# All low parts of the head stage's weight chunks on VectorE, the layer norm's chain split between two engines, one earlier load, two swapped buffers

## The chip, the cores and the metric
The kernel runs on the 8 cores of one Trainium2 chip, one launch, no exchange between the cores. Each core has TensorE (PE), VectorE (DVE), ScalarE (ACT), GpSimd (POOL) and SyncE (SP, which issues most DMAs). The metric is the device time of the slowest core in microseconds.

## What is computed
One pre-norm transformer layer in float32 on 4 sequences of 512 tokens, width 1024, 32 heads of 32:

```python
def attn(x):                       # causal in blocks of the sequence
    q, k, v = (split_heads(x @ W.T + b) for W, b in ((Wq, bq), (Wk, bk), (Wv, bv)))
    att = softmax(where(causal, q @ k.T / sqrt(32), -inf))
    return merge_heads(att @ v) @ Wo.T + bo
def ffn(x):                        # weights looked up: 4-bit codes, or 8-bit ones
    y_l, y_h = x @ dequant(qweight, lut4, 4).T, x @ dequant(qweight, lut8, 8).T
    return where(norm(x) > 64, y_h, y_l) + bias
x = x + attn(layernorm(x))
x = x + ffn(layernorm(x))
```

The 8-bit branch is a guarded program at the very end, entered only if a token's norm is over 64.

## The kernel before
Two cores share a sequence; each has 2 of its 4 token tiles of 128 as its own and computes keys and values for all 4. Products are made to float32 accuracy from pairs: ScalarE rounds a tile to a high part (fp32r), another engine subtracts it from the original to get the low part, and TensorE makes three products (high x high, high x low, low x high).

**Chunks.** The weights of the projections come in 32 chunks of 128x1024 (512 KB each): 0 and 1 are Q and K of head group 0, 2 to 9 are V, 10 to 23 are Q and K of groups 1 to 7, 24 to 31 are the output projection (`WO_CHUNK` = 24). `F_CHUNK` = 32 to 39 are the looked-up weights of the last layer, which are built on chip. `SLOT_CHUNK` = 14 is the first chunk that is split within the heads. For chunk n, SP loads it (`load_w`), ACT makes the high part (`split_hi`), POOL or DVE the low one (`split_lo`; its instruction is line 405 on either engine); `by_vector(n)` says which. Before, POOL makes those of chunks 0, 1, 12, 14, 16, 18, 20, 22, 24, 26 and 28, DVE all others. The pairs of high and low parts sit in a ring of 3 buffers; from chunk 24 on the ring has 7: three as before, then the space of `qk_parts`, two quarters of `xT_hi`, and the space of the first stack. A buffer is entered only when its old content is spent: `qk_parts` when all of its stacks have been copied, `xT_hi` when the last projection has read it.

**Stages.** First the normalization of 4 token tiles (`x_statistics`, POOL's six-step chain `rstd`, `x_normalize`), transposes (line 1218), projections Q and K of group 0 (lines 1130), then V (line 1227), then Q and K of group 1. Then the loop over 37 slots, one head per slot for 32 of them. In slot s TensorE makes the scores of head s+1 (lines 1148 to 1151), turns the row maxima of head s (line 1192), makes 12 steps of the projections in two halves (line 1130; there are none left from slot 23 on), the attention product of a pair in every second slot (line 1179), turns the pair's or group's output (1197, 1202), makes the transposed scores (1162 to 1165), and from slot 25 on steps of the output projection (line 1266) from the table `early`. Against that DVE takes the row maxima (842, 843), makes two operations per slot of the 4-bit lookup (`look_up`: masks at 870 and 879, `copy_predicated` at 857), the softmax division (974, 979), the low parts of attention outputs (986), of weight chunks (405) and of Q and K (832). POOL negates the maxima (two tiny operations, 569 and 571), makes half of the table leaves (556), and in every fourth slot one chunk's low part. ACT makes the high parts (664), leaves (690), exponentials (766) and copies out of PSUM. SP has one queue in order: loads of chunks, `stack(g)` (12 DMAs, line 452) and the residual (`load_late`).

**The end.** After the slots: the output projection's remaining steps, `x1_statistics` (residual, statistics), the chain on POOL, `x1_normalize`, transposes `turn_x1` (1333), high and low parts of x1 (782, 1019), and the last layer (`last_step`, line 1266) for own tile 0 and then tile 1, 8 steps each of six matmuls.

Everything within an engine runs in written order; between engines there are semaphores.

## Time and profile before

| | us |
|---|---|
| median of 3 runs | 308.57 (306.79 to 309.29) |
| the profiled execution | 307.09 |
| its slowest core, first to last instruction (span) | 305.2 |
| spans of the eight cores | 299.9 to 305.2 |
| TensorE busy on the slowest core | 260.4 (85%) |
| VectorE | 233.4 (76%) |
| ScalarE | 158.2 (52%) |
| GpSimd | 145.3 (48%) |

All rows are of the slowest core, 7. Times within the trace count from the first instruction of the core. A row of the timeline is: start, duration, engine, line, operation, output and inputs, shape, count, and in brackets the engine's idle time before it with what ended that idle time. "Busy" of TensorE is the time from a matmul's start to its modelled end.

### The profile page before, as it was taken

How to read it: one execution, taken by the hardware profiler on the slowest of the kernel's cores; microseconds unless marked ns; L12 is line 12 of the kernel's file. 1: busy time of each engine (PE TensorE's matmuls, PEld its weight loads, DVE VectorE, ACT ScalarE, POOL GpSimd, SP SyncE). 2: the span in 40 equal slices, each digit the busy share in tenths (PEclk: the TensorE clock that was granted, in tenths of full speed). 3: DMA queues.
4: the chain of work that ended last, by engine and by line, in shares of the span. 5: the costliest groups of instructions: out<-in, count | busy, mean ns of one | idle time of the engine just before them, and what ended most of it. 6: DMA issues, size and time to landing. Idle time of an engine off the chain costs nothing.

```text
span 305.2 us, 4434 instructions; the slowest of 8 cores (299.9 to 305.2 us)
## 1 busy us (share of the span) xinstructions
PE 260.4 (85%) x1593; PEld 207.0 (68%) x1593; DVE 233.4 (76%) x300; ACT 158.2 (52%) x215; POOL 145.3 (48%) x170
## 2 busy tenths in 40 slices
PE   0486999999897899989998999896869878979992
PEld 0376887888786687867776878774646656757781
DVE  1568589989479988798799888969994769577621
ACT  1224643451863468854964787459435573281500
POOL 3656453660555664718185647372945480045100
PEclk9999999999999999999999999999787799999997
DMA  6889477202506427225356251623586034000832
GB/s 144 167 204 347 126 138 172 84 5 78 140 22 158 112 59 156 90 66 131 108 131 163 69 134 34 170 53 93 133 256 228 1 65 72 2 0 0 104 108 73
DMA packets 16826, 33.55 MB, mean 110 GB/s; under 512 B 7808, under 2 KB 7808, under 8 KB 16800
## 3 DMA queue, kind: packets, MB, share of 16 engines
q1 hardware_dynamic: 16064, 31.02, 39.3%
q0 software_dynamic: 736, 2.20, 4.9%
q8 instruction: 15, 0.25, 0.4%
q14 instruction: 11, 0.09, 0.1%
HBM read 22.72 MB, written 1.05 MB: 78 GB/s over the span
## 4 chain that ended last, share of the span: by engine, by line
PE 48%; DVE 15%; issue 9%; ACT 8%; POOL 8%; DMA 5%; SPq 5%; ACTq 0%; DVEq 0%; POOLq 0%
PE k_ps L1130 10%; SPq L452 5%; PE score_ps L1266 5%; PE score_ps L1227 4%; PE st_ps L1227 4%; DVE look L857 3%; PE q_ps L1130 3%; DMA ffn_w<-x 3%; PE q_ps L1266 2%; PE pv_ps L1179 2%; PE k_ps L1266 2%; PE st_ps L1162 2%; PE q_ps L1227 2%; PE pv_ps L1227 2%; PE tr_ps L1227 2%
## 5 line engine op out<-in xcount | busy, mean ns | idle before, releaser
L569 POOL TENSOR_SCALAR max_cols<-row_max 128x2 fp32r<-128x2 f32 x32 | 27.7, 864 | 65.0 <-DVE row_max L843 64.9
L556 POOL TENSOR_SCALAR look<-masks,lut_diff,lut 128x1024 f32<-128x1024 uint16 x23 | 41.7, 1815 | 31.1 <-DVE masks L879 23.8
L857 DVE COPY_PREDICATED ffn_w<-masks,look 128x1024 int32<-128x1024 uint16 x24 | 40.5, 1687 | 0.6
L857 DVE COPY_PREDICATED look<-masks,look 128x1024 int32<-128x1024 uint16 x24 | 33.3, 1386 | 4.6 <-POOL look L556 4.6
L690 ACT ACTIVATE look<-masks,lut,lut_diff 128x1024 f32<-128x1024 uint16 x22 | 27.3, 1239 | 9.2 <-DVE ffn_w L857 9.1
L766 ACT ACTIVATE probs<-st_ps 128x768 f32<-128x768 f32 x32 | 25.9, 811 | 11.0 <-PE st_ps L1165 10.6
L1130 PE MATMUL k_ps<-xT_hi,w_hi 128*128 128x512 f32 (+1 forms) x72 | 28.4, 395 | 1.3 <-POOL w_lo L405 1.3
L1130 PE MATMUL k_ps<-xT_hi,w_lo 128*128 128x512 f32 (+1 forms) x72 | 26.6, 370 | 0.0
L1130 PE MATMUL k_ps<-xT_lo,w_hi 128*128 128x512 f32 (+1 forms) x72 | 26.6, 369 | 0.0
L870 DVE TENSOR_TENSOR masks<-words,places 128x1024 uint16<-128x1024 uint16 x32 | 25.8, 821 | 0.0
L842 DVE TENSOR_REDUCE row_max<-score_ps 128x1 f32<-128x256 f32 x32 | 13.5, 422 | 15.3 <-PE score_ps L1151 15.3
L736 ACT ACTIVATE stack<-tr_ps 4x256 fp32r<-4x256 f32 x32 | 12.1, 377 | 25.3 <-PE tr_ps L1192 25.1
L1179 PE MATMUL pv_ps<-probs,values 128*33 128x256 f32 (+1 forms) x256 | 23.9, 329 | 1.3 <-ACT probs L766 1.3
L1130 PE MATMUL q_ps<-xT_hi,w_hi 128*128 128x256 f32 x64 | 20.8, 325 | 2.2 <-DVE xT_lo L827 1.4
L1192 PE MATMUL tr_ps<-identr,max_cols 128*100 128x128 f32 x64 | 12.4, 276 | 11.7 <-POOL max_cols L571 7.2
L843 DVE TENSOR_REDUCE row_max<-score_ps 128x1 f32<-128x512 f32 x32 | 22.0, 687 | 0.0
L664 ACT ACTIVATE w_hi<-w_raw 128x1024 fp32r<-128x1024 f32 x12 | 12.6, 1054 | 17.4 <-DMA w_raw<-w_chunks 12.8
L1162 PE MATMUL st_ps<-stack 100*128 100x128 f32 (+1 forms) x128 | 21.6, 292 | 0.0
L1179 PEld LDWEIGHTS pv_ps<-probs,values 128*33 128x33 f32 x256 | 13.4, 111 | 11.2 <-issue 2.2
L1130 PE MATMUL q_ps<-xT_lo,w_hi 128*128 128x256 f32 x64 | 18.9, 295 | 0.0
L1130 PE MATMUL q_ps<-xT_hi,w_lo 128*128 128x256 f32 x64 | 18.8, 294 | 0.0
L1192 PEld LDWEIGHTS tr_ps<-identr,max_cols 128*100 128x100 f32 x64 | 8.4, 172 | 15.0 <-issue 6.9
(270 smaller groups left out, 722.6 us busy)
## 6 DMA issues: line engine op xcount, KB each, us to landing
stack<-qk_parts SPq DMA_DIRECT2D x96, 96.0 KB, 2.2
w_raw<-w_chunks SPq DMA_DIRECT2D x14, 512.0 KB, 6.1
early<-w_chunks SPq DMA_DIRECT2D x14, 512.0 KB, 6.6
ffn_w<-x SPq DMA_DIRECT2D x4, 512.0 KB, 5.2
late<-w_chunks SPq DMA_DIRECT2D x4, 512.0 KB, 5.2
late<-x SPq DMA_DIRECT2D x2, 512.0 KB, 9.0
late<-bo POOLq DMA_DIRECT2D x2, 512.0 KB, 5.8
late<-fbias POOLq DMA_DIRECT2D x2, 512.0 KB, 8.4
```

The lines of the kernel that those rows point to most:

```text
L556: pool.tensor_scalar(look_buffer(o, LEAF_TO[j]).bitcast(F32), low_bit[:, :], lut_diff[:, o, j:j + 1], lut[:, o, 2 * j:2 * j + 1], ALU.mult ...
L569: pool.tensor_scalar(hi, row_max[par][:, :], -1.0, None, ALU.mult).then_inc(neg_max_hi, 1)
L690: act.activation(look_buffer(o, LEAF_TO[j]).bitcast(F32), low_bit[:, :], ACT.Identity, bias=lut[:, o, 2 * j:2 * j + 1], scale=lut_diff[:, ...
L766: act.activation(probs[s % PROBS][:, :], st_ps[:, 0:6 * P], ACT.Exp, scale=SCALE)\
L843: dve.tensor_reduce(row_max[par][:, 1:2], score_ps[:, 512:1024], AXIS.X, ALU.max).then_inc(max_done, 1)
L857: dve.copy_predicated(dst, masks[plane][:, :], src).then_inc(dq_done, 1)
L870: dve.tensor_tensor(masks[plane][:, :].rearrange("p (s h) -> p s h", s=SPAN), halves.unsqueeze(1).to_broadcast([P, SPAN, D // SPAN]), plac ...
L1130: return pe.matmul(proj_bank(n % 2)[:, t0:t1], w[:, kt * P:(kt + 1) * P], xt[:, kt, t0:t1], start=start, stop=(i == STEPS - 1 and t1 == (Q ...
L1162: pe.matmul(st_ps[:, at:at + QN - q0], ks[:, tile * P:(tile + 1) * P], qs[:, q0:QN], start=(at % 512 == 0), stop=False)
L1179: mm = pe.matmul(pv_ps[rows, q0:QN], values[:, tile, 2 * pair + place, :], probs[(2 * pair + place) % PROBS][:, at:at + QN - q0], start=(i ...
L1227: mm = pe.matmul(banks[2 * t + half], a[:, kt, tokens], w[:, half * 512:(half + 1) * 512], start=(kt == 0 and part == 0), stop=(kt == KT - ...
L1266: mm = pe.matmul(banks[OUT_BANKS[2 * t + half]], a[:, kt, tokens], w[:, half * 512:(half + 1) * 512], start=(kt == 0 and part == 0), stop= ...
```

## The change
- `by_vector`: only chunks 0 and 12 stay with POOL. Chunk 1 and the eight chunks 14, 16, ... 28 go to VectorE, in the slots in which POOL made them, behind the two look-ups of the slot.
- The normalization's chain: POOL only raises to the power -1/2 (`power`); the sum before it and the Newton step behind it are four small VectorE operations (`halve`, `rstd`) instead of five of POOL's. In the first stage tile 0 is normalized before the statistics of tile 1, ScalarE takes tile 0's copies before chunk 0, and the low part of chunk 1 comes on VectorE right behind the last `x_normalize`.
- Loads: chunk 27 is issued together with 26 in slot 22 (before: slot 24), and 28 to 31 each one step (two slots) earlier in SP's order.
- Buffers: chunks 27 and 28 (and 34, 35) take the quarters of `xT_hi`, chunks 29 and 36 the space of `qk_parts`.
- The output projection for tile 0 in slots 25 to 31 is laid out in halves of three matmuls, in the middle and at the end of slots.
- The end: the order of the last output step, `turn_x1`, the last layer's steps and the low parts changes; tile 0 is normalized before any last-layer chunk is split, and three more chunks' low parts come between tile 0's and tile 1's statistics.

```diff
 def by_vector(n):
-    return V_CHUNK <= n < SLOT_CHUNK - 2 or n >= WO_CHUNK + RING + 2 or n > V_CHUNK and n % 2 == 1
+    return n not in (0, SLOT_CHUNK - 2)
...
-        w_hi += [w_parts[:, 0], xT_pairs[0], xT_pairs[2], w_stack[:, 0]]
-        w_lo += [w_parts[:, 1], xT_pairs[1], xT_pairs[3], w_stack[:, 1]]
+        w_hi += [xT_pairs[0], xT_pairs[2], w_parts[:, 0], w_stack[:, 0]]
+        w_lo += [xT_pairs[1], xT_pairs[3], w_parts[:, 1], w_stack[:, 1]]
...
-                if s % 2 == 0 and WO_CHUNK + 3 <= n < F_CHUNK + 1:
-                    load_w(n - 1)
+                if s % 2 == 0 and WO_CHUNK + 3 <= n:
+                    if n == WO_CHUNK + 3:
+                        load_w(n - 1)
+                    load_w(n)
...
+            def power(t, number):
+                pool.wait_ge(sum_done, number + 1)
+                pool.tensor_tensor(ln_rs[:, 1, t:t + 1], ln_rs[:, 0, t:t + 1], neg_half[:, 0:1], ALU.pow)\
+                    .then_inc(power_done, 1)
...
-            for t in range(TILES):
-                if t == OWN:
-                    pool.wait_ge(xn_done, OWN)
-                    split_lo(pool, 0)
-                pool.wait_ge(stats_done, t + 1)
-                rstd(ln_mv[:, t:t + 1, 1], [ln_rs[:, i, t:t + 1] for i in range(4)])
-            pool.wait_ge(xn_done, TILES)
-            split_lo(pool, 1)
+            power(0, 0)
+            power(1, 1)
+            pool.wait_ge(xn_done, OWN)
+            split_lo(pool, 0)
+            power(2, 2)
+            power(3, 3)
...
-            split_hi(0)
             for t in range(TILES):
                 for half in range(2):
                     x_hi(t, half, banks[X_BANKS[t] + half])
-                if t == 1:
-                    split_hi(1)
+                if t < 2:
+                    split_hi(t)
...
-            for n in range(F_CHUNK, F_CHUNK + 5):
+            for n in range(F_CHUNK, F_CHUNK + 3):
                 split_hi(n)
             x1_hi(0)
-            for n in range(F_CHUNK + 5, F_CHUNK + 7):
+            for n in range(F_CHUNK + 3, F_CHUNK + 7):
                 split_hi(n)
...
+            def halve(t, number):
+                dve.wait_ge(stats_done, number + 1)
+                dve.tensor_scalar(ln_rs[:, 0, t:t + 1], ln_mv[:, t, 1:2], EPS, None, ALU.add).then_inc(sum_done, 1)
+                step(dve.tensor_scalar(ln_rs[:, 2, t:t + 1], ln_mv[:, t, 1:2], EPS, -0.5, ALU.add, ALU.mult))
+
+            def rstd(t, number):
+                v = [ln_rs[:, i, t:t + 1] for i in range(4)]
+                dve.wait_ge(power_done, number + 1)
+                step(dve.tensor_scalar(v[0], v[2], v[1], v[1], ALU.mult, ALU.mult))
+                step(dve.tensor_scalar(v[3], v[0], 1.5, v[1], ALU.add, ALU.mult))
...
             x_statistics(0)
+            x_normalize(0)
             x_statistics(1)
-            x_normalize(0)
             x_normalize(1)
...
             x_normalize(3)
+            split_lo(dve, 1)
             x_lows(2)
...
             x1_statistics(0)
+            x1_normalize(0)
             split_lo(dve, F_CHUNK)
-            split_lo(dve, F_CHUNK + 1)
-            x1_normalize(0)
-            split_lo(dve, F_CHUNK + 2)
             x1_lo(0)
+            for n in range(F_CHUNK + 1, F_CHUNK + 5):
+                split_lo(dve, n)
             x1_statistics(1)
-            split_lo(dve, F_CHUNK + 3)
-            split_lo(dve, F_CHUNK + 4)
+            split_lo(dve, F_CHUNK + 5)
             x1_normalize(1)
-            split_lo(dve, F_CHUNK + 5)
             split_lo(dve, F_CHUNK + 6)
             x1_lo(1)
...
-            early = {HEADS - 7: [(0, 0)], HEADS - 6: [(1, 0)], HEADS - 5: [(2, 0)], HEADS - 3: [(3, 0)],
-                     HEADS - 1: [(4, 0)], HEADS: [(0, 1)], HEADS + 1: [(5, 0), (1, 1)],
+            middle_half = {HEADS - 7: (0, 0), HEADS - 5: (1, 1), HEADS - 3: (3, 0), HEADS - 1: (4, 0)}
+            last_half = {HEADS - 7: (0, 1), HEADS - 6: (1, 0), HEADS - 5: (2, 0), HEADS - 4: (2, 1),
+                         HEADS - 3: (3, 1), HEADS - 1: (4, 1)}
+            early = {HEADS: [(0, 1)], HEADS + 1: [(5, 0), (1, 1)],
                      HEADS + 3: [(2, 1), (6, 0)], HEADS + 4: [(3, 1)]}
...
-            for kt in range(4, KT):
+            for kt in range(4, KT - 1):
                 output_step(kt, 1)
...
             turn_x1(0)
+            output_step(KT - 1, 1)
             pe.wait_ge(x_lo_done, 2 * (TILES + 1))
-            for kt in range(KT - 3):
+            for kt in range(KT - 2):
                 last_step(kt, 0)
             turn_x1(1)
-            last_step(KT - 3, 0)
             last_step(KT - 2, 0)
```

## Rows read from the trace of the kernel before
**Rows 1.** Busy time per stretch: start:end, length, engines (instructions), granted clock, DMA, GB/s.
```profile
0.00:26.75 26.75, 10.97 (x56) 9.73 (x57) 13.90 (x24) 8.40 (x13) 14.75 (x41) 1.00 0.79 193
32.70:77.60 44.90, 44.85 (x192) 35.56 (x191) 40.93 (x37) 19.75 (x19) 20.39 (x9) 1.00 0.41 100
88.90:211.00 122.10, 112.31 (x832) 88.90 (x832) 106.82 (x146) 79.34 (x115) 66.84 (x68) 1.00 0.45 108
211.00:252.00 41.00, 32.95 (x211) 24.38 (x208) 31.51 (x39) 23.44 (x33) 25.50 (x24) 0.83 0.48 132
```
**Rows 2.** Waits from 88 to 252: who waited for whom, us, times, longest.
```profile
PE tr_ps L1192 <- POOL max_cols L571: 7.2, 6, 1.9
PE tr_ps L1197 <- ACT stack L736: 4.1, 6, 1.1
...
DVE row_max L842 <- PE score_ps L1151: 15.3, 9, 3.4
```
**Rows 3.** Timeline of the first stage, columns as told above.
```profile
7.97 0.57 POOL L547 TENSOR_TENSOR ln_rs<-ln_rs,neg_half 128x1 f32<-128x1 f32 x1
...
10.47 0.76 DVE L821 TENSOR_SCALAR ffn_w<-ffn_w,ln_mv,ln_rs 128x1024 f32<-128x1024 f32 x1
13.09 0.81 DVE L821 TENSOR_SCALAR ffn_w<-ffn_w,ln_mv,ln_rs 128x1024 f32<-128x1024 f32 x1 [1.86 <-POOL ln_rs L551]
...
24.33 2.36 POOL L405 TENSOR_TENSOR w_lo<-w_raw,w_hi 128x1024 fp32r<-128x1024 f32 x1 [0.93 <-DVE ffn_w L821]
...
26.75 0.39 PE L1130 MATMUL k_ps<-xT_hi,w_hi 128*128 128x256 f32 x1 [1.35 <-POOL w_lo L405]
```
**Rows 4.** Timeline in the heads: GpSimd's and VectorE's low parts, and what ran beside.
```profile
99.12 2.38 POOL L405 TENSOR_TENSOR w_lo<-w_raw,w_hi 128x1024 fp32r<-128x1024 f32 x1
99.28 3.41 DVE L857 COPY_PREDICATED look<-masks,spare 128x1024 int32<-128x1024 uint16 x1
...
103.51 1.35 DVE L857 COPY_PREDICATED look<-masks,look 128x1024 int32<-128x1024 uint16 x1
103.67 1.22 POOL L569 TENSOR_SCALAR max_cols<-row_max 128x2 fp32r<-128x2 f32 x1 [2.17 <-DVE row_max L843]
106.37 0.36 PE L1192 MATMUL tr_ps<-identr,max_cols 128*100 128x128 f32 x2 [0.76 <-POOL max_cols L571]
108.76 1.22 DVE L405 TENSOR_TENSOR w_lo<-w_raw,w_hi 128x1024 fp32r<-128x1024 f32 x1
...
166.81 0.36 PE L1192 MATMUL tr_ps<-identr,max_cols 128*100 128x128 f32 x2 [1.15 <-POOL max_cols L571]
...
240.32 2.88 DVE L857 COPY_PREDICATED ffn_w<-masks,look 128x1024 int32<-128x1024 uint16 x1
```
**Rows 5.** Timeline from 206 to 229: SP's issues, chunk 27's high part, TensorE's waits.
```profile
211.60 7.35 SPq L452 DMA_DIRECT2D stack<-qk_parts  x12
...
224.65 1.06 ACT L664 ACTIVATE w_parts<-late 128x1024 fp32r<-128x1024 f32 x1 [4.46 <-DMA late<-w_chunks]
226.07 0.36 PE L1192 MATMUL tr_ps<-identr,max_cols 128*100 128x128 f32 x2 [1.86 <-POOL max_cols L571]
227.28 0.69 PE L1197 MATMUL tr_ps<-ident,pair_out 128*128 128x128 f32 x2 [0.85 <-ACT stack L736]
```
**Rows 6.** Busy time per stretch, as rows 1, of 4 us each.
```profile
216.00:220.00 4.00, 4.00 (x19) 2.95 (x19) 3.97 (x7) 2.24 (x3) 3.92 (x4) 0.57 0.67 160
228.00:232.00 4.00, 4.00 (x15) 3.31 (x15) 1.94 (x4) 0.81 (x1) 3.04 (x2) 0.50 1.08 360
240.00:244.00 4.00, 4.00 (x19) 3.06 (x18) 3.24 (x4) 1.44 (x2) 2.03 (x1) 0.57 0.01 2
```
**Rows 7.** Timeline of the end: the second normalization and TensorE's three waits.
```profile
270.94 1.18 DVE L821 TENSOR_SCALAR look<-late,ln_mv,ln_rs 128x1024 f32<-128x1024 f32 x1 [0.64 <-POOL ln_rs L551]
...
272.18 1.09 PE L1333 MATMUL st_ps<-ident,look 128*128 128x128 f32 x8 [0.49 <-DVE look L821]
...
274.85 0.50 PE L1266 MATMUL q_ps<-w_hi,x1T 128*128 128x512 f32 x1 [1.57 <-DVE x1T L1019]
...
281.33 1.18 DVE L821 TENSOR_SCALAR look<-late,ln_mv,ln_rs 128x1024 f32<-128x1024 f32 x1 [1.55 <-POOL ln_rs L551]
...
282.57 0.66 PE L1333 MATMUL pv_ps<-ident,look 128*128 128x128 f32 x4 [0.54 <-DVE look L821]
```
**Rows 8.** Spans and clocks of two of the eight cores.
```profile
core 4: 299.9 us, clock 0.983
core 7: 305.2 us, clock 0.972
```
**Rows 9.** Timeline: a small VectorE operation, and a VectorE low part beside a GpSimd leaf.
```profile
45.82 2.35 POOL L556 TENSOR_SCALAR spare<-masks,lut_diff,lut 128x1024 f32<-128x1024 uint16 x1
...
47.17 2.06 DVE L405 TENSOR_TENSOR w_lo<-early,w_hi 128x1024 fp32r<-128x1024 f32 x1
...
108.02 0.17 DVE L974 RECIPROCAL inv_sum<-tr_ps 128x4 f32<-128x4 f32 x1
```

More of the change, by code:

```diff
@@ L321, in build @@
         stats_done = sem("stats_done")
+        sum_done = sem("sum_done")
+        power_done = sem("power_done")
         rstd_chain = sem("rstd_chain")
-        rstd_done = sem("rstd_done")
         xn_done = sem("xn_done")
@@ L536, in _ @@
         def _(pool):
-            chain = [0]
-            def rstd(var, v):
-                def step(instruction):
-                    chain[0] += 1
-                    instruction.then_inc(rstd_chain, 1)
-                    pool.wait_ge(rstd_chain, chain[0])
-                step(pool.tensor_scalar(v[0], var, EPS, None, ALU.add))
-                step(pool.tensor_tensor(v[1], v[0], neg_half[0:var.shape[0], 0:var.shape[1]], ALU.pow))
-                step(pool.tensor_tensor(v[2], v[1], v[1], ALU.mult))
-                step(pool.tensor_tensor(v[2], v[2], v[0], ALU.mult))
-                step(pool.tensor_scalar(v[2], v[2], -0.5, 1.5, ALU.mult, ALU.add))
-                pool.tensor_tensor(v[3], v[1], v[2], ALU.mult).then_inc(rstd_done, 1)
+            def power(t, number):
+                pool.wait_ge(sum_done, number + 1)
+                pool.tensor_tensor(ln_rs[:, 1, t:t + 1], ln_rs[:, 0, t:t + 1], neg_half[:, 0:1], ALU.pow)\
+                    .then_inc(power_done, 1)
             def leaf(o, j):
@@ L636, in _ @@
             for t in range(OWN):
-                pool.wait_ge(stats_done, TILES + t + 1)
-                rstd(ln_mv[:, t:t + 1, 1], [ln_rs[:, i, t:t + 1] for i in range(4)])
+                power(t, TILES + t)
             for t in range(OWN):
@@ L818, in statistics, with step @@
                 dve.bn_aggr(dst, ln_bn[:, :, :].rearrange("p a b -> p (a b)")).then_inc(stats_done, 1)
+            chain = [0]
+            def step(instruction):
+                chain[0] += 1
+                instruction.then_inc(rstd_chain, 1)
+                dve.wait_ge(rstd_chain, chain[0])
+            def halve(t, number):
[7 more added lines that the diff above has]
+                step(dve.tensor_scalar(v[3], v[0], 1.5, v[1], ALU.add, ALU.mult))
             def normalize(dst, src, t):
@@ L916, in x_statistics @@
                 statistics(x_in[t], t, ln_mv[:, t, :])
+                halve(t, t)
             def x_normalize(t):
-                dve.wait_ge(rstd_done, t + 1)
+                rstd(t, t)
                 normalize(x_in[t], x_in[t], t)
@@ L1259, in _, with token_layer @@
             pe.wait_ge(v_copied, 2 * TILES)
-            def token_layer(first_chunk, kt, t, hi_part, lo_part, done):
+            def token_layer(first_chunk, kt, t, hi_part, lo_part, done, halves=range(HALVES)):
                 hi, lo = chunk(first_chunk + kt)
                 tokens = slice(t * P, (t + 1) * P)
-                for half in range(HALVES):
+                for half in halves:
                     for part, (a, w) in enumerate(((hi_part, hi), (hi_part, lo), (lo_part, hi))):
@@ L1289, in output_step, with output_half @@
                     mm.then_inc(out_done, 1)
-            early = {HEADS - 7: [(0, 0)], HEADS - 6: [(1, 0)], HEADS - 5: [(2, 0)], HEADS - 3: [(3, 0)],
-                     HEADS - 1: [(4, 0)], HEADS: [(0, 1)], HEADS + 1: [(5, 0), (1, 1)],
+            def output_half(kt, half):
+                pe.wait_ge(tr_free, turned("group", kt))
+                if kt == 0:
+                    pe.wait_ge(qk_lo_done, 2 * GROUPS)
+                token_layer(WO_CHUNK, kt, 0, attT_hi, attT_lo, None, (half,))
+            middle_half = {HEADS - 7: (0, 0), HEADS - 5: (1, 1), HEADS - 3: (3, 0), HEADS - 1: (4, 0)}
+            last_half = {HEADS - 7: (0, 1), HEADS - 6: (1, 0), HEADS - 5: (2, 0), HEADS - 4: (2, 1),
+                         HEADS - 3: (3, 1), HEADS - 1: (4, 1)}
+            early = {HEADS: [(0, 1)], HEADS + 1: [(5, 0), (1, 1)],
                      HEADS + 3: [(2, 1), (6, 0)], HEADS + 4: [(3, 1)]}
@@ L1307, in _ @@
                     attend((s - 2) // 2)
+                if s in middle_half:
+                    output_half(*middle_half[s])
                 for f in fills[:1]:
@@ L1313, in _ @@
                 steps = until
+                if s in last_half:
+                    output_half(*last_half[s])
                 if s < HEADS + 4:
```

8 lines of the change are left out of this document (4 added, 4 removed).

## The prediction
> **What bounds the kernel.** I read the spans of the cores first [rows 8]: they lie within 5.3 us, and the slowest, core 7, is the one the rows are of. Then the busy time per stage [rows 1]. V's stage (32.7 to 77.6) is TensorE's alone: 44.85 busy of 44.90, so whatever starts it earlier moves it as a whole. The first 26.75 us are different: TensorE is busy 10.97 of them and waits for the normalization. In the heads up to 211 TensorE is busy 112.3 of 122.1 and VectorE 106.8: both are close to full, TensorE sets the pace in most slots, and what it loses is 9.8 us. From 211 to 252 it loses 8.1 of 41.0, and the granted clock averages 0.83.
>
> The waits name who ends TensorE's idle time between 88 and 252 [rows 2]: 7.2 us wait for GpSimd's negated maxima, 4.1 for ScalarE's copy into the stack. GpSimd is no bound; in the timeline it gets the maxima late, because VectorE is late. VectorE in its turn waits 15.3 us for scores in nine places, so it has slack, but not in the same slots.
>
> **The low parts in the heads.** GpSimd's low part takes 2.38 us [rows 4]. At 99.12 it starts, and the `copy_predicated` that VectorE starts at 99.28 takes 3.41 us where the same operation at 103.51 takes 1.35. This repeats beside each of the eight low parts that move: first 3.41, last 2.88 (at 240.32), the stretched operations are 15.4 us longer in sum than the same ones elsewhere. On VectorE one low part costs 1.22 [rows 4], so eight cost 9.8. VectorE's net is -5.6 us, spread evenly, and its order in a slot stays: the low part stands where the stretch ended. Behind it in those slots wait the next maxima, GpSimd's negation and TensorE's turn; they come 0.7 us (5.6 over 8) earlier on the mean and 2.05 - 1.22 = 0.8 earlier in slot 1. TensorE waits just there: 0.76 at 106.37 and 1.15 at 166.81 [rows 4], the two cases before 211 that follow a stretched lookup directly. I book -0.8 and -1.1, so -1.9. The bound on one side is 0 (VectorE was not the last in any other slot), on the other all 5.6.
>
> TensorE needs a chunk's low part two slots after it is made, as it is for the odd chunks now, so nothing is late there. The small operations behind it on GpSimd's queue gain: its negations and leaves no longer queue behind 2.38 us.
>
> Here the Trainium skill has a rule that speaks against the change (SBUF - State Buffer, "SBUF: two separate sides"): GpSimd and VectorE share a pair of ports as an exclusive lock, and a VectorE operation with two SBUF inputs takes it too against a GpSimd operation that reads SBUF. By it the eight new low parts can themselves hold up GpSimd. That the two engines hold each other up in this kind of operation stands in the trace: a VectorE low part beside a leaf took 2.06 instead of 1.22 [rows 9]. It is a rival below.
>
> **The first stage.** Before, tile 0 waits behind tile 1's statistics and each tile behind GpSimd's chain of six, of which the power is 0.57 [rows 3]; tile 1's normalization starts at 13.09 after 1.86 of waiting. After: four small VectorE operations. The nearest row of one is 0.17 [rows 9], 0.2 with its gap, so 0.4 ahead of the power and 0.4 behind, and 0.57 + 0.1 for the power: tile 0 starts 1.5 earlier, tile 1 (statistics 1.5, then 0.4, 0.6 and 0.4 from 9.6) at 12.5, 0.6 earlier, and Q's projection with it. Tiles 2 and 3: their statistics start 0.6 earlier and get 0.8 of small operations more; the fourth normalization starts at about 22.0 instead of 23.44. Behind it GpSimd made chunk 1's low part, from 24.33, 2.36 us, and K started at 26.75 [rows 3]. Now VectorE makes it from 22.8 to 24.0 and K starts at 24.1: -2.65. The low parts of tiles 2 and 3 come behind it, four of about 0.65, done at 26.5; K's second half needs them 2.85 after its start, at 26.95, so they are covered by 0.4 (without that cover the loss is what they are late). V then starts 2.65 earlier, its chunk 2 needs its low part by 30.0 and gets it at about 29.2. V is TensorE-bound, so the whole 2.65 arrives at the heads. Bounds: 1.35 (only TensorE's wait for GpSimd goes) and 3.3 (a core whose tile 1 arrives late gains 1.2 instead of 0.6 there).
>
> **The load of chunk 27 and its buffer.** SP issues it behind the twelve DMAs of the last stack (7.35 us from 211.60), and ScalarE stands 4.46 us before it, to 224.65 [rows 5]. Behind ScalarE's wait are the pair's copy, an exponential and the stack's copy. TensorE waits 1.86 and 0.85 [rows 5] and then runs from about 226.5 to 233.3 at the lower clock: 0.50 in the row from 228 [rows 6], 1.2 instead of 2.4 GHz. After: chunk 27 is issued before the stack, some 5 to 12 us earlier, its buffer is free from slot 23 on, so ScalarE doesn't wait. The next in line is VectorE with GpSimd's negation: of the 1.86 about 0.8 stays, since VectorE there is 1.0 earlier (2.17 of stretch less 1.22) and no more. So -1.9 idle. The low clock followed this gap; TensorE's work of some 3.3 us ran at half speed there, so it cost 3.3. Two more such stretches follow gaps of 1.4 and 1.9 [rows 6] and may shift or stay, so I book only part of it, -1.6. Chunks 28 to 31 come earlier as well; their loads leave SP's queue without a stretch that anyone waits for, and with 512 KB each they land between 219 and 230, ahead of their ScalarE slots.
>
> **Halves.** They change no work; each puts 0.7 us of matmuls (three at 0.23) where TensorE waits for ScalarE's stack copy, in slots 25, 27, 29 and 31. Of these waits (4.1 in six places, two of them before 211) 0.47, 1.14 and 0.47 remain beside the 0.85 already counted. VectorE then is the next bound in slot 29 and leaves -1.0. Middle of the bounds 0 and -2.1.
>
> **The end.** Before: TensorE waits 0.49, 1.57 and 0.54 around the two normalizations [rows 7], VectorE 0.64 and 1.55 for GpSimd's chain. The first normalization starts 2.2 earlier, since the chain of 3.5 us becomes 1.3; TensorE turns tile 0 at 270.1 without a wait, makes the last output step under the copies, and starts the last layer at 272.8, -2.0. But VectorE then has four low parts (1.22 each, less overlap 4.5), statistics of tile 1 (2.8) and 0.4 before chunk 37's low part, which is ready at 281.6, while TensorE wants it at 279.8. It stands 1.9 us, and tile 1's first step comes at 285.7 instead of 286.46. Of the 2.0 only -0.7 stays; bounds +1 (the clock falls after the new gap) and -2.0.
>
> **Sum** for core 7: -2.65 - 1.9 - 1.9 - 1.6 - 1.0 - 0.7 = -9.75. The profiled execution took 307.09, so 297.3; the median of the runs shown is 1.5 above it, so 298.8. I say 299.
>
> **Rivals.**
> 1. *The gains in the heads are hidden (no return of the port, clock stretches stay).* For it: VectorE waited 15.3 us for scores [rows 2], so in many slots its time isn't missed; the low clock also came at 216 and 240 after other gaps [rows 6]. Against it: the waits at 106.37 and 166.81. Then only the start (2.65), the chunk's wait (1.9) and the end (0.7) count, 5.3 in all: 303.3.
> 2. *VectorE's low parts hold up GpSimd* (the rule above). Each of eight would delay a negation or a leaf by up to 0.84, what the leaf cost the low part (2.06 - 1.22) [rows 9]; eight times that is 6.7, against 9.75: 305.5. Against it: the low part stands behind the look-ups, when the slot's negation has mostly been made.
> 3. *Slower.* The place is VectorE's queue in the eight slots: the low parts cost 9.8 on the path, and the stretches don't go, because GpSimd's leaves take their place beside `copy_predicated`. With the start and the chunk's wait gained (4.5), 308.6 + 9.8 - 4.5 = 313.9. It decides if VectorE's net cost exceeds 4.5 + 0.7; the rows say -5.6.
> 4. *The chunk isn't earlier or only moves the wait to chunk 28.* Then 1.9 and 1.6 fall away: 302.3.
> 5. *More than booked:* all low-clock stretches go (rows 6 hold about 6 us of work at half speed): 294.
>
> **Numbers.** Likeliest 0.50 (299, own range 296.5 to 301.5); rivals 1 and 4 together 0.25; rival 2 0.09; rival 3 0.06; rival 5 0.10. A range of 295 to 305 leaves out most of rivals 2, 3 and half of 5, some 0.18. A difference of 1% (3.1 us) is about what a measurement of this kernel can tell from none. Faster by over 1% is below 305.5: 0.50 + 0.25 + half of rival 2 + 0.10, less something for what I haven't seen: 0.82. Within 1%: 0.12. Slower: 0.06.
>
> **What would show each step.** K's first matmul at 24.1 and V's stage shortened by nothing; no VectorE `copy_predicated` over 2.5 us beside a chunk's low part, and 17 or so low parts of 1.22 on VectorE in the heads; no wait of ScalarE for a DMA at chunk 27; granted clock near 1.00 between 224 and 232; a TensorE wait of some 1.9 us before chunk 37's step, and the last layer's first matmul about 2 us nearer to the last output step. Wrong would be: negations of GpSimd that start late behind VectorE's low parts, a new wait at chunk 28 or for K's second half, or a clock stretch in the last layer.

## The result and the profile after

The changed kernel takes 299.28 us (median of 4 runs, 297.86 to 299.58); the kernel before, run on the same chip, 307.68. The ratio is 0.972, 95% interval 0.965 to 0.978. The forecast was 299. In some executions of any of these kernels the cores of a die show a lower granted clock and take some per cent longer; every time, ratio and trace below is of the executions without that.

The profiled execution took 299.58, its slowest core 297.8. That is core 4, whose tile 0 arrived at 7.7 us; core 7 got it at 6.06 as in the rows of before (6.03) and needs 295.7 for 305.2. The rows below are core 7's, unless said otherwise.

Because arrivals differ, I compare stretches between landmarks: the arrival of tile 0 (first statistics), K's first matmul, ScalarE's stack copies of heads 24, 28 and 31 (counted from 0; the expectations call the first the 24th), the last layer's first matmul and its first for own tile 1. Each number is a difference of two start times in the timeline, as a mean over the eight cores. The last column is the time that a core spends at the lower clock between 204 and 252, from the granted clock in windows of 4 us (a mean of 0.57 in one counts as 3.4 us at the lower of the two levels).

| mean of 8 cores, us | arrival to K | to copy 24 | to 28 | to 31 | to last layer | to its tile 1 | sum | low clock |
|---|---|---|---|---|---|---|---|---|
| before | 21.3 | 183.2 | 22.5 | 14.2 | 26.8 | 11.6 | 279.5 | 10.7 |
| after | 19.3 | 181.7 | 19.5 | 13.2 | 24.8 | 13.2 | 271.7 | 6.8 |
| difference | -2.0 | -1.5 | -2.9 | -1.0 | -2.0 | +1.6 | -7.8 | -3.8 |

Stages of core 7 after (columns as [rows 1], the same four stretches):

```profile
0.00:24.97 24.97, 11.00 (x57) 9.66 (x57) 16.09 (x38) 7.20 (x10) 9.98 (x30) 1.00 0.80 190
30.92:75.77 44.85, 44.80 (x192) 35.56 (x191) 40.88 (x37) 19.76 (x19) 20.43 (x9) 1.00 0.36 112
87.06:207.41 120.35, 111.59 (x832) 88.72 (x832) 102.37 (x152) 79.56 (x115) 55.31 (x62) 1.00 0.43 114
207.41:242.60 35.19, 29.14 (x204) 20.63 (x201) 29.84 (x42) 23.59 (x33) 20.99 (x22) 0.91 0.50 136
```

V's stage is as long as it was. In the heads TensorE's busy time is the same (111.6 for 112.3); its idle time falls from 9.8 to 8.8. VectorE, with six more low parts in that stretch (13 for 7), is busy for 4.4 us less (102.4 for 106.8). The last stretch is 5.8 shorter, with a mean clock of 0.91 for 0.83.

Waits of TensorE and VectorE between 87 and 243, answering to [rows 2]:

```profile
DVE row_max L851 <- PE score_ps L1161: 14.6, 11, 3.2
PE tr_ps L1202 <- POOL max_cols L564: 6.3, 5, 2.4
...
PE tr_ps L1207 <- ACT stack L724: 1.2, 2, 0.8
```

The first stage, answering to [rows 3]; it shows one thing that wasn't expected:

```profile
9.10 0.81 DVE L830 TENSOR_SCALAR ffn_w<-ffn_w,ln_mv,ln_rs 128x1024 f32<-128x1024 f32 x1
...
12.84 0.81 DVE L830 TENSOR_SCALAR ffn_w<-ffn_w,ln_mv,ln_rs 128x1024 f32<-128x1024 f32 x1
...
22.30 0.29 POOL L593 TENSOR_SCALAR_AFFINE_SELECT mask_kq<-mask_kq 128x128 bf16<-128x128 bf16 x1
...
22.41 1.38 DVE L830 TENSOR_SCALAR ffn_w<-ffn_w,ln_mv,ln_rs 128x1024 f32<-128x1024 f32 x1
...
24.97 0.39 PE L1140 MATMUL k_ps<-xT_hi,w_hi 128*128 128x256 f32 x1
```

The last normalization takes 1.38 instead of 0.81: GpSimd, which has nothing else left to do there, now writes its masks and constants beside it. In the heads, answering to [rows 4] (slot 1, then the operation that waited 1.15 before):

```profile
97.45 1.34 DVE L866 COPY_PREDICATED look<-masks,spare 128x1024 int32<-128x1024 uint16 x1
98.68 1.21 DVE L406 TENSOR_TENSOR w_lo<-w_raw,w_hi 128x1024 fp32r<-128x1024 f32 x1
...
103.61 0.36 PE L1202 MATMUL tr_ps<-identr,max_cols 128*100 128x128 f32 x2
...
157.65 0.36 PE L1202 MATMUL tr_ps<-identr,max_cols 128*100 128x128 f32 x2 [1.42 <-POOL max_cols L564]
...
163.35 0.37 PE L1202 MATMUL tr_ps<-identr,max_cols 128*100 128x128 f32 x2
```

3.41 us of lookup have become 1.34 plus a low part of 1.21, and the waits of 0.76 and 1.15 are gone. But a new one of 1.42 stands at 157.65, one head ahead of the second. The eight cores tell it apart. The wait of 0.76 before head 3's turn was on all of them and is gone on all. The second was 1.15 before head 15's turn on cores 3 and 7 and about 1.4 before head 14's on the other six; after the change one of about 1.4 before head 14's is left on five cores.

Around chunk 27 and behind it, answering to [rows 5] and [rows 6]:

```profile
216.25 1.06 ACT L653 ACTIVATE xT_hi<-late 128x1024 fp32r<-128x1024 f32 x1
...
218.70 1.19 POOL L562 TENSOR_SCALAR max_cols<-row_max 128x2 fp32r<-128x2 f32 x1 [3.41 <-DVE row_max L852]
219.98 1.26 POOL L564 TENSOR_TENSOR max_cols<-row_max,max_cols 128x2 fp32r<-128x2 f32 x1
...
221.39 0.36 PE L1202 MATMUL tr_ps<-identr,max_cols 128*100 128x128 f32 x2 [0.57 <-POOL max_cols L564]
...
238.28 0.36 PE L1202 MATMUL tr_ps<-identr,max_cols 128*100 128x128 f32 x2 [2.44 <-POOL max_cols L564]
```
```profile
216.00:220.00 4.00, 4.00 (x25) 2.75 (x22) 3.97 (x6) 2.06 (x4) 1.21 (x2) 0.58 0.64 148
...
228.00:232.00 4.00, 3.40 (x23) 2.36 (x22) 2.78 (x7) 3.56 (x5) 0.78 (x2) 1.00 0.06 24
...
240.00:244.00 4.00, 4.00 (x24) 2.13 (x24) 3.54 (x4) 1.19 (x3) 2.37 (x3) 0.59 0.98 147
```

ScalarE doesn't wait for the chunk (on no core), TensorE waits 0.57 instead of 1.86, and of three stretches at the low clock the middle one is gone. The 0.57 is not the rule: it stands on cores 5, 6 and 7. Cores 0 to 3 still wait 1.85 before the same turn, head 27's, as core 0 does here, and core 4 waits 2.77 one head earlier.

```profile
221.32 0.57 PE L1202 MATMUL tr_ps<-identr,max_cols 128*100 128x128 f32 x2 [1.85 <-POOL max_cols L564]
```

The longest wait left in the heads, 2.44 before head 31's turn (about that on all cores), was 1.48 on core 7 before (1.46 to 2.19 on the eight). The end, answering to [rows 7]:

```profile
263.33 0.50 PE L1276 MATMUL q_ps<-w_hi,x1T 128*128 128x512 f32 x1 [0.17 <-DVE x1T L1031]
...
272.16 0.96 PE L1276 MATMUL q_ps<-w_stack,x1T 128*128 128x512 f32 x3 [1.59 <-DVE w_stack L406]
```

The new wait before chunk 37's step is 1.59 us; it is 1.6 on every core.

### The profile page after: what moved, and what is told of

Its sections match the earlier page's. It is cut to its first block, busy times and chain, and to the rows that moved or that the text cites. A ratio compares the mean times of both kernels' runs of the same rounds, so it can differ in the third digit from the quotient of the medians.

```text
span 297.8 us, 4437 instructions; the slowest of 8 cores (292.9 to 297.8 us)
## 1 busy us (share of the span) xinstructions
PE 258.0 (87%) x1593; PEld 204.6 (69%) x1593; DVE 232.5 (78%) x333; ACT 158.4 (53%) x215; POOL 117.8 (40%) x131
## 4 chain that ended last, share of the span: by engine, by line
PE 57%; DVE 18%; ACT 8%; issue 7%; POOL 6%; DMA 2%; DVEq 0%; POOLq 0%; ACTq 0%
PE k_ps L1140 12%; PE score_ps L1276 6%; PE pv_ps L1189 5%; PE score_ps L1237 4%; PE st_ps L1237 4%; PE q_ps L1140 3%; DVE look L866 3%; PE st_ps L1172 2%; DMA ffn_w<-x 2%; PE q_ps L1276 2%; PE tr_ps L1217 2%; DVE ln_bn L803 2%; ACT ffn_w L686 2%; PE tr_ps L1202 2%; POOL max_cols L564 2%
## 5 line engine op out<-in xcount | busy, mean ns | idle before, releaser
L562 POOL TENSOR_SCALAR max_cols<-row_max 128x2 fp32r<-128x2 f32 x32 | 27.1, 847 | 75.1 <-DVE row_max L852 75.1
L549 POOL TENSOR_SCALAR look<-masks,lut_diff,lut 128x1024 f32<-128x1024 uint16 x23 | 43.1, 1877 | 33.2 <-DVE masks L888 25.8
L866 DVE COPY_PREDICATED ffn_w<-masks,look 128x1024 int32<-128x1024 uint16 x24 | 35.1, 1463 | 0.6
L879 DVE TENSOR_TENSOR masks<-words,places 128x1024 uint16<-128x1024 uint16 x32 | 26.6, 847 | 0.0
L1189 PE MATMUL pv_ps<-probs,values 128*33 128x256 f32 (+1 forms) x256 | 25.2, 341 | 1.4 <-ACT probs L754 1.3
L724 ACT ACTIVATE stack<-tr_ps 4x256 fp32r<-4x256 f32 x32 | 12.1, 377 | 25.0 <-PE tr_ps L1202 24.8
L1189 PEld LDWEIGHTS pv_ps<-probs,values 128*33 128x33 f32 x256 | 13.8, 114 | 12.0 <-issue 3.1
L543 POOL TENSOR_TENSOR ln_rs<-ln_rs,neg_half 128x1 f32<-128x1 f32 x6 | 3.4, 559 | 41.0 <-DVE ln_rs L818 41.0
L1172 PEld LDWEIGHTS st_ps<-stack 100*128 100x128 f32 x128 | 18.1, 199 | 1.2 <-issue 1.2
L1140 PE MATMUL q_ps<-xT_lo,w_hi 128*128 128x256 f32 x64 | 18.8, 293 | 0.0
```

Source lines behind the costliest of these rows:

```text
L549: pool.tensor_scalar(look_buffer(o, LEAF_TO[j]).bitcast(F32), low_bit[:, :], lut_diff[:, o, j:j + 1], lut[:, o, 2 * j:2 * j + 1], ALU.mult ...
L562: pool.tensor_scalar(hi, row_max[par][:, :], -1.0, None, ALU.mult).then_inc(neg_max_hi, 1)
L866: dve.copy_predicated(dst, masks[plane][:, :], src).then_inc(dq_done, 1)
L879: dve.tensor_tensor(masks[plane][:, :].rearrange("p (s h) -> p s h", s=SPAN), halves.unsqueeze(1).to_broadcast([P, SPAN, D // SPAN]), plac ...
L1140: return pe.matmul(proj_bank(n % 2)[:, t0:t1], w[:, kt * P:(kt + 1) * P], xt[:, kt, t0:t1], start=start, stop=(i == STEPS - 1 and t1 == (Q ...
L1172: pe.matmul(st_ps[:, at:at + QN - q0], ks[:, tile * P:(tile + 1) * P], qs[:, q0:QN], start=(at % 512 == 0), stop=False)
```

## The experiments

The runs take one part back, do one part alone, or add or move one thing. "Against" is the sum column of the landmarks against the changed kernel (271.7), or against before (279.5) for the two kernels built on it. It is of one execution. The mean span of the eight cores over all executions (three to nine of a run) gives the same differences within 0.6 us, except for run 12: there it is 0.0, and not -0.9.

| run | median us | ratio to before (95%) | to K | to copy 24 | to 28 | to 31 | against | low clock |
|---|---|---|---|---|---|---|---|---|
| 1 low parts back | 302.80 | 0.983 (0.979 to 0.986) | 19.3 | 183.2 | 21.7 | 13.7 | +4.2 | 11.5 |
| 2 before, only low parts | 306.07 | 0.994 (0.991 to 0.998) | 21.4 | 181.9 | 21.5 | 14.0 | -2.3 | 10.7 |
| 3 two inputs added | 303.17 | 0.985 (0.982 to 0.988) | 19.4 | 183.3 | 21.1 | 13.9 | +4.0 | 11.1 |
| 4 one input added | 300.93 | 0.976 (0.972 to 0.980) | 19.4 | 182.1 | 20.7 | 13.4 | +1.8 | 7.2 |
| 5 old loads, buffers | 302.00 | 0.983 (0.978 to 0.988) | 19.2 | 181.8 | 20.7 | 13.2 | +1.0 | 9.4 |
| 6 old steps | 300.36 | 0.978 (0.971 to 0.984) | 19.1 | 181.9 | 19.9 | 14.3 | +1.4 | 8.9 |
| 7 old start | 301.12 | 0.979 (0.975 to 0.984) | 21.5 | 181.7 | 19.6 | 13.1 | +2.1 | 6.4 |
| 8 both ends edited | 298.05 | 0.968 (0.965 to 0.971) | 18.5 | 181.7 | 19.7 | 13.2 | -1.0 | 8.1 |
| 9 only three low parts back | 302.29 | 0.979 (0.969 to 0.989) | 19.4 | 181.6 | 22.0 | 13.7 | +3.1 | 11.5 |
| 10 before, only loads, buffers | 306.94 | 0.995 (0.992 to 0.999) | 21.7 | 183.1 | 22.3 | 14.0 | +0.1 | 11.5 |
| 11 negation on VectorE | 302.71 | 0.982 (0.974 to 0.989) | 18.8 | 186.0 | 20.0 | 12.2 | +2.8 | 6.4 |
| 12 the same, last four heads | 299.62 | 0.971 (0.968 to 0.974) | 18.9 | 182.7 | 19.8 | 11.9 | -0.9 | 3.4 |

The medians of the kernel before lay between 307.6 and 308.8 from one batch to another, so times of different batches are compared by their ratios.

**1. The low parts back to GpSimd.**

```diff
-    return n not in (0, SLOT_CHUNK - 2)
+    return n not in (0, SLOT_CHUNK - 2) and not (SLOT_CHUNK <= n <= WO_CHUNK + 4 and n % 2 == 0)
```

> The changed kernel with the low parts of the eight chunks 14, 16, ... 28 given back to GpSimd; all else as changed. Theory (a two-input GpSimd subtraction holds VectorE's copy_predicated up for its whole length, and the row maxima behind it): copy_predicated of 3.3 to 3.6 us beside the low parts again, TensorE's waits of 0.7 to 1.9 us for max_cols back, the stretch to the 24th stack copy longer by about 1.9 us, and some 1.5 to 2 us more after it (chunks 24, 26, 28): about 302.8 us. Rival A (the heads are limited elsewhere, all of the gain is from the load, the buffers and the output steps): 299.3, the 24th stack copy where it was. Rival B (the parts only work together, without the low parts the clock falls three times again): 305 to 307.

Measured 302.80. Timeline of this run on core 7, slot 1 and slot 25:

```profile
95.41 2.39 POOL L406 TENSOR_TENSOR w_lo<-w_raw,w_hi 128x1024 fp32r<-128x1024 f32 x1
...
95.56 3.42 DVE L866 COPY_PREDICATED look<-masks,spare 128x1024 int32<-128x1024 uint16 x1
...
99.96 1.21 POOL L562 TENSOR_SCALAR max_cols<-row_max 128x2 fp32r<-128x2 f32 x1 [2.17 <-DVE row_max L852]
...
102.65 0.36 PE L1202 MATMUL tr_ps<-identr,max_cols 128*100 128x128 f32 x2 [0.77 <-POOL max_cols L564]
...
216.09 2.37 POOL L406 TENSOR_TENSOR w_lo<-late,w_hi 128x1024 fp32r<-128x1024 f32 x1
...
216.12 3.55 DVE L866 COPY_PREDICATED look<-masks,spare 128x1024 int32<-128x1024 uint16 x1
...
223.29 0.36 PE L1202 MATMUL tr_ps<-identr,max_cols 128*100 128x128 f32 x2 [1.86 <-POOL max_cols L564]
```

The stretches, the wait of 0.77 in slot 1 and a wait of 1.86 behind slot 25 are back, this last one with chunk 27 loaded early. Of the 1.5 us up to copy 24, 0.9 come at copy 3, behind slot 1. GpSimd's negation there starts after 2.17 us of idle time, when VectorE's maxima are done: it is VectorE's lookup that was late, and not GpSimd's queue behind its own low part. Rival A falls. Of rival B the first half comes true, the time at the low clock is 11.5 us instead of 6.8, but not its 305 us.

**2. The low parts alone, on the kernel before** (its `by_vector` with the chunks 14 to 28 added).

> The kernel before with only the low parts of chunks 14, 16, ... 28 moved to VectorE. Theory: the 24th stack copy comes 1.9 us earlier, the stretches at the low clock stay with the load of chunk 27 and the order of steps, so the time falls from 307.7 to about 305.5. Rival A: no change, 307.7. Rival B (the low parts are what triggers the low clock): 300 to 302.

306.07, 0.6 above the theory. Up to copy 24 it takes 1.3 less (181.9 for 183.2), not 1.9; behind it 1.1 comes, and ScalarE still waits for the DMA at chunk 27 (4.24 us on core 5).

**3 and 4. GpSimd gets other work in the same slots.** Nothing depends on the private tile.

```diff
+                if n is not None and SLOT_CHUNK <= n <= WO_CHUNK + 4 and n % 2 == 0:
+                    for i in range(4):
+                        ...
+                        pool.tensor_tensor(own_room[:, :], own_room[:, :], own_room[:, :], ALU.subtract)...
```

Run 4 has `pool.tensor_scalar(own_room, own_room, 1.0, 0.0, ALU.mult, ALU.add)` in its place.

> The changed kernel, with a GpSimd subtraction of a private tile from itself, four pieces of 128x256 (together the size of one low part, two inputs from SBUF), added in each of the eight slots in which GpSimd made low parts before. No result depends on it. Theory (the two inputs hold VectorE up): VectorE's copy_predicated beside them takes 2.5 to 3.5 us instead of 1.35, and the time rises by 2 to 3.5 us to about 302. Rival (what cost time was the row maxima waiting behind GpSimd's own work): VectorE's rows stay at 1.35, the time rises by 1 to 2 us all the same, and as much in the next run with one input.

> As the run before, but the four pieces are a multiplication and addition of constants with one input from SBUF, the form of GpSimd's leaves. Theory: VectorE's copy_predicated stays at 1.35 us beside them and the time within 0.5 us of 299.3. Rival (GpSimd's time alone delays the maxima): the same rise of 1 to 2 us as with two inputs.

303.17 and 300.93. The pieces by the tile's view (min/median/max in ns), run 3 on core 1 and then run 4 on core 2, and VectorE's low part in slot 1 of each:

```profile
L627 POOL TENSOR_TENSOR own_room<-own_room x32: 609/644/2939, 98.3 to 240.2; 128x256 f32<-128x256 f32 x32
...
100.00 1.62 DVE L408 TENSOR_TENSOR w_lo<-w_raw,w_hi 128x1024 fp32r<-128x1024 f32 x1
```
```profile
L627 POOL TENSOR_SCALAR own_room<-own_room x32: 403/410/2504, 97.8 to 238.0; 128x256 f32<-128x256 f32 x32
...
99.29 1.42 DVE L408 TENSOR_TENSOR w_lo<-w_raw,w_hi 128x1024 fp32r<-128x1024 f32 x1
```

Here I was wrong in two ways. With four pieces no lookup beside them took over 1.81 us: VectorE waits for at most the piece that is running (1.62 - 1.22 = 0.40, within one piece of 0.64). And one input holds VectorE as two do, by its own shorter length (1.42 - 1.22 = 0.20, piece 0.41); so run 4 costs 1.8 and not under 0.5. The pieces wait as well, up to 2.9 us for one of 0.61. So both forms, each reading SBUF, held these VectorE instructions, and how long one piece is sets how long. What the rise of 4.0 and 1.8 is made of isn't separated. In slot 1 of run 4 GpSimd is idle for 0.3 us before head 3's negation, so only VectorE's holds move that one; in run 3 the negation follows the last piece without idle time, and both may count. The rival, GpSimd's time by itself, is not ruled out there.

**5. The old loads and buffers in the changed kernel.**

> The changed kernel with SP's old order of loads (chunk 27 alone in slot 24, 28 to 31 two slots later) and the old pairs of buffers for chunks 27, 28 and 29. Theory (chunk 27's late arrival holds ScalarE up, with it the maxima and the stack copies): ScalarE waits some 4 us for the DMA of chunk 27 again, TensorE waits 1.9 us behind it and then runs at the low clock around 228 to 232, the stretch from the 24th to the 28th stack copy 3 to 3.5 us longer: about 302.7 us. Rival A (with VectorE no longer held up there is slack enough for the late chunk): 299.3 to 299.8. Rival B (the chunk's place is worth only the wait, the clock falls elsewhere anyway): 301.2.

302.00, which is 2.7 above the changed kernel and near the theory, but +1.0 on the mean core of the profiled execution (+1.4 by the mean spans of all three): the loss is uneven, and the metric takes the slowest core. Core 2, the slowest:

```profile
221.06 1.06 ACT L651 ACTIVATE w_parts<-late 128x1024 fp32r<-128x1024 f32 x1 [5.22 <-DMA late<-w_chunks]
...
220.95 0.57 PE L1200 MATMUL tr_ps<-identr,max_cols 128*100 128x128 f32 x2 [1.85 <-POOL max_cols L562]
```

ScalarE waits for the DMA on all cores, 1.2 to 5.2 us. On the four cores with 1.2 to 3.3 the stretch from copy 24 to 28 takes 18.8 to 21.3, on the four with 4.6 to 5.2 it takes 20.3 to 22.3. TensorE's wait of 1.85 is put down to the maxima, not to the chunk, and the changed kernel has the same wait on cores 0 to 3. Rival A falls by the time; of the theory the stretch of 3 to 3.5 us is not there, the mean is 1.1.

**6. The old steps.** `early` as before, the two tables of halves empty.

> The changed kernel with the output projection's steps for tile 0 in slots 25 to 31 whole, at the ends of slots, as before. Theory: what the halves fill is worth about 1.0 us: 300.3 us, the difference between the 24th and the 31st stack copy. Rival A (TensorE has the same work in the same slots, so nothing): 299.3. Rival B (the halves are what keeps the clock up): three low stretches per core again, 302 or more.

300.36, +1.4 by the landmarks, 1.1 of it between copies 28 and 31. The theory had 1.0. Of TensorE's waits for the stack copy two come back on core 7:

```profile
211.73 0.44 PE L1207 MATMUL tr_ps<-ident,pair_out 128*128 128x128 f32 x2 [0.47 <-ACT stack L724]
...
222.32 0.44 PE L1207 MATMUL tr_ps<-ident,pair_out 128*128 128x128 f32 x2 [0.47 <-ACT stack L724]
```

**7. The old start.** The whole chain and chunk 1's low part on GpSimd again, tile 1's statistics ahead of tile 0's normalization.

> The changed kernel with the first stage as before: the whole chain of six steps on GpSimd, chunk 1's low part on GpSimd, the statistics of tile 1 ahead of the normalization of tile 0; the end keeps its new order. Theory: K's first matmul 1.8 us later against the arrival of tile 0, and all of it at the end: 301.1 us. Rival A (hidden behind the loads of V's chunks): 299.3. Rival B (the whole 2.65 us of the prediction's sum): 301.9.

301.12; K comes 2.2 later on the mean core, and the sum grows by 2.1. Nothing of it is hidden.

**8. Both ends edited.** Two costs that the trace of after shows are taken away.

```diff
+            pool.wait_ge(xn_done, TILES)
             pool.tensor_copy(identb[:, :], ident[:, :]).then_inc(consts, 1)
...
-    return n not in (0, SLOT_CHUNK - 2)
+    return n not in (0, SLOT_CHUNK - 2, F_CHUNK + 5)
...
-            for t in range(OWN):
-                power(t, TILES + t)
+            power(0, TILES)
+            wait_low(pool, F_CHUNK + 4)
+            split_lo(pool, F_CHUNK + 5)
+            power(1, TILES + 1)
...
-            split_lo(dve, F_CHUNK + 5)
```

> The changed kernel with two more edits. GpSimd waits for the last normalization of the first stage before it writes its constants, so that tile 3's normalization takes 0.81 us and not 1.38: K's first matmul 0.57 us earlier. And GpSimd makes chunk 37's low part in the last layer, once VectorE has made chunk 36's, while VectorE adds and takes the statistics of tile 1: tile 1's first matmul of the last layer about 0.75 us earlier. Together 298.0 us. Rival A (GpSimd's subtraction holds VectorE's additions and statistics up by its length of 2.4 us): only the start's gain or less, 298.7 to 300.5. Rival B (the start's gain is taken back by the wait for the chunks of V): 298.6.

298.05. On core 7:

```profile
22.25 0.81 DVE L833 TENSOR_SCALAR ffn_w<-ffn_w,ln_mv,ln_rs 128x1024 f32<-128x1024 f32 x1
...
23.14 1.21 POOL L589 CAST identb<-ident 128x128 bf16<-128x128 f32 x1 [2.19 <-DVE ffn_w L833]
...
269.55 1.28 DVE L1019 TENSOR_TENSOR late<-score_ps,late 128x512 f32<-128x512 f32 x2
270.87 1.29 DVE L806 BATCH_NORM_STATS2 ln_bn<-late 128x6 f32<-128x512 f32 x2
...
269.72 2.41 POOL L406 TENSOR_TENSOR w_stack<-ffn_w,w_stack 128x1024 fp32r<-128x1024 f32 x1 [9.18 <-DVE w_parts L406]
```

The normalization is back at 0.81, and the cast waits instead (1.21 for 0.30 elsewhere). At the end GpSimd's subtraction of 2.41 us leaves VectorE's additions and statistics as they are (1.28 and 1.29 for the pair, 1.28 and 1.28 without it): the additions read one input from PSUM, the statistics have one input. -0.8 at the start and -0.6 for tile 1 of the last layer; 0.3 is lost between.

**9. Only chunks 24, 26 and 28 back to GpSimd.**

> The changed kernel with only the low parts of chunks 24, 26 and 28 given back to GpSimd (in the run with all eight: stretch to the 24th stack copy 1.0 us longer, the one after it to the 31st 2.4 us longer by the median of the cores, 4.0 us in all). Theory (each held-up VectorE operation costs only where VectorE has no slack, which is behind slot 22): nothing up to the 24th stack copy, 2 to 2.5 us behind it: 301.7 us. Rival (the eight act alike, 0.5 us each): 1.5 us in all, 300.8, of it 0.5 before the 24th copy (chunk 24's).

302.29, +3.1, nothing up to copy 24 and 2.9 from there to copy 31, more than I gave it. Three low parts bear three quarters of what all eight cost (4.2), and not alike: chunk 24's, made before copy 24, costs nothing, chunk 26's makes copy 28 come 2.4 later, and chunk 28's adds 0.5 by copy 31. The ones before copy 24 cost 1.5 together in run 1.

**10. Only the loads and buffers, on the kernel before.**

> The kernel before with only the earlier load of chunk 27 (and 28 to 31) and the swapped buffer pairs. Theory (ScalarE's 4.5 us of idle time at chunk 27's high part is one of several things late there, VectorE's held-up operations another): the idle time goes, the stretch between the 24th and 28th stack copy 1.5 to 2 us shorter: 305.9 us. Rival A (the held-up VectorE sets the pace there anyway): 307.6. Rival B (the wait and the low clock behind it go at once, as the prediction's sum has it): 304.1.

306.94. On core 5:

```profile
220.83 1.06 ACT L666 ACTIVATE xT_hi<-late 128x1024 fp32r<-128x1024 f32 x1
...
226.54 0.36 PE L1194 MATMUL tr_ps<-identr,max_cols 128*100 128x128 f32 x2 [1.87 <-POOL max_cols L573]
```

ScalarE's wait is gone on all cores, and the landmarks are nearly those of before (22.3 for 22.5 between copies 24 and 28): the wait before head 27's turn is 1.83 to 1.87 on all eight cores. Over all executions the change isn't quite nothing: the ratio is 0.995 (0.992 to 0.999), about 1.4 us, and the mean span falls by 0.4. So rival A holds but for that rest: VectorE, held up, and with it the negation, was as late as the chunk.

**11 and 12. The negation of the maxima on VectorE.** For all heads, then for the last four, both on top of run 8.

> The kernel of the run with the two ends edited, with the negation of the row maxima (two operations of 128x2 per slot) moved from GpSimd to VectorE, right behind the maxima. On GpSimd the two take 0.2 us alone but 1.2 and 1.8 us beside a copy_predicated of VectorE. Theory (the two engines hold one another up by whole instructions, so that a tiny operation pays for a long one on the other side): TensorE's 7 us of waits for max_cols fall to under 2, the clock stays up in at least one more stretch of 4 us, VectorE works some 15 us longer: 295.5 us. Rival (VectorE is full in 205 to 226, so the added 0.5 us per slot comes out at the end there, and GpSimd's waits were hidden elsewhere): 299.5 or more.

302.71. The two operations by the tile's view, on GpSimd after the change and on VectorE here:

```profile
L562 POOL TENSOR_SCALAR max_cols<-row_max x32: 209/671/1293, 85.4 to 235.6; 128x2 fp32r<-128x2 f32 x32
L564 POOL TENSOR_TENSOR max_cols<-row_max,max_cols x32: 197/198/1797, 86.8 to 236.9; 128x2 fp32r<-128x2 f32 x32
```
```profile
L839 DVE TENSOR_SCALAR max_cols<-row_max x32: 169/169/645, 84.6 to 240.8; 128x2 fp32r<-128x2 f32 x32
L841 DVE TENSOR_TENSOR max_cols<-row_max,max_cols x32: 162/165/978, 85.1 to 241.0; 128x2 fp32r<-128x2 f32 x32
```

The second block is core 5's. The two operations are faster, and from copy 28 to 31 it gains 1.1, but up to copy 24 it loses 4.2 against run 8. There TensorE now waits for VectorE's other products, on core 5:

```profile
PE q_ps L1139 <- DVE qk_parts L825: 3.1, 2, 2.4
PE tr_ps L1201 <- DVE att L990: 2.7, 4, 1.7
```

The first wait isn't there after the change, the second is 1.0 in sum. And it is at the low clock for 3.0 us on the mean core before 204, where the changed kernel never is. The theory is wrong in sign, and the rival in its place: the loss lies before 204, not in 205 to 226.

> The kernel with the two ends edited (298.05 us), with the negation of the row maxima on VectorE for the last four heads only. With all heads there, the stretch from the 28th to the 31st stack copy was 1.2 us shorter (11.9 for 13.1) and the stretch up to the 24th 4.4 us longer. Theory (at the last maxima GpSimd's two operations take 1.2 us each beside a copy_predicated, TensorE and GpSimd's next leaf wait for them, and VectorE has time again there): 1.2 us from the 28th to the 31st copy, the stretch to the 24th unchanged at 181.8: 296.8 us. Rival (the gain between the 28th and 31st copy came from what the earlier slots had shifted): 298.1.

299.62, ratio 0.971, no better than run 8. The part in question is as expected (11.9 for 13.2), and between 204 and 252 each core is at the low clock for 3.4 us only (cores 0 and 6 for 3.4 more around 104). But up to copy 24 it takes 1.0 more, which was expected to stay. In the code VectorE's wait for its own maxima stands ahead of the test for the last four heads, so it waits in all slots; that this is the cause is not shown, as a version without that wait wasn't run.

## Why the prediction was right, and which terms were not

The forecast of 299 for 299.28 is right in its sum, with two terms misplaced, and that the sum came out so near is in part luck. It booked 3.5 us where taking the part back costs 1.0 to 1.4 on the mean core, and nothing where taking back costs 2.9. On core 7 the predicted sum was -9.75 and the landmarks give -10.0; on the mean core it is -7.8, and the slowest core is another one after the change. The terms aren't additive either: the parts taken back (runs 1, 5, 6, 7) and the end come to 9.1, more than the 7.8.

- **Start**, predicted -2.65: -1.8 on core 7, -2.0 on the mean. The mechanism is right (run 7, nothing hidden). The fourth normalization began at 22.41, not 22.0, and took 1.38, not 0.81: the step that counted it at its usual length left out what GpSimd would do beside it once its queue was short. K started at 24.97 instead of 24.1. Run 8 gives 0.5 of it back on core 7, 0.8 on the mean.
- **Heads to 211**, -1.9: -1.8 on core 7, -1.5 on the mean (runs 1 and 2 move this stretch by 1.3 to 1.5 either way). The first named wait went on all cores and brought 0.9 by copy 3, for 0.8 booked. The second, booked at 1.1, brought 0.35 on the mean (copies 10 to 16), since a wait of 1.4 one head earlier stays on five cores. The prediction read core 7 alone, and cores differ by who comes first: on core 7 of before GpSimd's low part around 160 caught the lookup ahead of the maxima, on core 1 the one behind them; from copy 8 to 16 they took 41.1 and 40.3.
- **Chunk 27's wait and the clock behind it**, -3.5 together: this is the step that failed. Taken back alone it costs 1.0 to 1.4 on the mean core and 2.7 on the slowest (run 5), done alone it brings 0.4 on the mean core and about 1.4 on the slowest (run 10). The row "ScalarE waits for the DMA" was the wait that ended last there, but VectorE behind GpSimd's low part was only little earlier. The prediction saw that something would be next, and put what stays of TensorE's 1.86 at 0.8. It is 0.6 on three cores and 1.85 on four; what decides between the two isn't known. The gaps that it names for the other two low stretches (1.4 and 1.9) don't stand in rows 6; the trace of before has 1.4 and 1.7.
- **The low parts behind 211**: booked at nothing of their own, measured 2.9 taken back (run 9) and 1.1 done alone (run 2). 2.4 of the 2.9 is chunk 26's, at 216. There VectorE is full (3.88 to 3.97 of 4.00 us busy in each window of 4 us from 208 to 224 after the change), so a lookup of 3.5 us moves the next maxima, their negation and TensorE's turn; before 204 its waits for scores (13.8 us) leave room, and six stretches cost 1.5. The same 15.4 us of stretch was there to be split by slot; I took only the two waits that followed a stretch directly. Of the eight stretched operations two, near 138 and 198, were not a `copy_predicated` but the mask's `tensor_scalar` (2.64 us for 0.42); the sum of 15.4 holds with them.
- **Halves**, -1.0: 1.4 (run 6).
- **End**, -0.7: -0.5 on core 7, -0.4 on the mean. The last layer's first matmul is 2.1 us nearer (2.0 foretold) and the new wait is 1.6 (1.9 foretold).

Of the rivals, 1 (303.3), 4 (302.3), 3 (slower) and 5 (294) are out. Rival 2 said that VectorE's low parts hold GpSimd up in turn. They do: two of GpSimd's leaves with one beside them take 3.28 us in all (106.30 on core 7), where one at its own length takes 1.20 (210.40). And its negations, 0.2 us each, take 1.2 beside a lookup. But the low part comes behind the lookups, and the sum shows no such price; no run isolates it.

On the lock itself, the traces first: in the pairs shown the instruction that starts first runs at its normal length and the second takes about the rest of the first on top, in both directions (2.39 against 3.42 in run 1; a cast of 0.30 against 1.21 in run 8). The Trainium skill ("SBUF — State Buffer", section "SBUF: two separate sides") says just that: whichever starts first has the shared ports for the whole instruction. It names VectorE's operations in a two-port mode, those with two SBUF inputs against a GpSimd operation that reads SBUF, and GpSimd's, so it spoke against my guess that GpSimd's one input would be free in run 4, and for the untouched additions from PSUM in run 8; both measured so.
